# Three of four convolution groups as half-length filters on even and odd columns, with weight moves and residual sums of the tail reordered

### Which function is being tuned?

```python
x = x + attn0(layernorm(x)) + ffn0(layernorm(x))
xn = layernorm(x)
# 128 blocks of 64 x 64 x 16 taps; the 1024 positions are 16 rows of 64, the 256 channels are the "time"
x_unfold = xn.reshape(2, 16, 64, 256)[:, cols].reshape(2, 128 * 64, 256)
o = conv_general_dilated(x_unfold, W, window_strides=(1,), padding=[(15, 0)], feature_group_count=128)
y = zeros.at[:, rows].add(o.reshape(2, 128, 64, 256))
x = x + y + einsum('bsd,od->bso', ternary_quantize(xn), w_rram)
```

### What does the change do?

Group 0 keeps its 16 full products for each batch. For groups 1 to 3 the 16 taps are split into even and odd ones, and the columns into even and odd ones. With E and O the filters of 8 taps, and e and o the even and odd columns, three filters of 8 taps are computed: (E + O) on the odd columns, and E and O each on a difference of neighbouring columns. The first serves both the even and the odd outputs; the others are added to one of them each. One product takes both batches, 2 × 128 columns. VectorE makes the sums of weights (`w_sum`) and the two planes of differences, ScalarE copies the odd columns (`xd`).

Beside it: SyncE moves the weights of groups 2 and 3 only after the last gather has landed; GpSimd zeroes the convolution's padding ahead of its wait for the last expert output and no longer between gathers; ScalarE's square root takes epsilon as its bias in place of an addition on VectorE; and before the last down product TensorE keeps one whole residual sum and two identity products, the rest comes after it.

```diff
--- before.py
+++ after.py
@@ -104,6 +106,8 @@
         w2 = [w.rearrange("p (h j m) -> p h j m", h=2, j=TAPS)
               for w in (kvr0[:, :, :, :, :].rearrange("p a c q t -> p (a c q t)")[:, 0:2 * MW],
                         ring[:, :, :].rearrange("p n w -> p (n w)"), acc[:, 0:2 * MW], acc[:, 2 * MW:4 * MW])]
+        xd = part(BATCH * (NROW // 2) * 3 * HW).rearrange("p (b i q k) -> p b i q k", b=BATCH, i=NROW // 2, q=3)
+        w_sum = part((SUPERS - 1) * MW).rearrange("p (s j m) -> p s j m", s=SUPERS - 1, j=TAPS)
         spare = part(MW).rearrange("p (h j o) -> p h j o", h=2, j=TAPS)
         halved = part(2 * MW).rearrange("p (h j q o) -> p h j q o", h=2, j=TAPS, q=2)
...
@@ -463,6 +470,7 @@
                 if s == 2:
                     for n in range(2):
                         sp.wait_ge(s_ws[n], 64)
+                    sp.wait_ge(s_gy[3], 64)
                 for half in range(2):
                     for col in range(2):
                         sp.dma_start(w2[s][64 * col:64 * col + 64, half, :, :].rearrange("p j m -> p (j m)"),
@@ -556,11 +564,10 @@
                 add_block(n, n % RING, n // RING + 1)
 
             g.wait_ge(s_y, MT)
+            g.memset(xc[:, :, :, 0:KS - 1], 0.0).then_inc(s_zz, 1)
             for n in range(2):
                 g.wait_ge(s_ys[n], 16 * ((MT + 1 - n) // 2 + 1))
             for i in range(NT):
-                if i == 4:
-                    g.memset(xc[:, :, :, 0:KS - 1], 0.0).then_inc(s_zz, 1)
                 g.indirect_dma_start(out=yg[:, i, :], out_offset=None, in_=slots_y,
                                      in_offset=bass.IndirectOffsetOnAxis(ap=pos_i[:, i:i + 1], axis=0))\
                     .then_inc(s_gy[i // 4], 16)
@@ -733,7 +740,8 @@
 
             def root(m):
                 a.wait_ge(s_v1, m + 1)
-                a.activation(ve[:, 4 * m:4 * m + 4], ve[:, 4 * m:4 * m + 4], ACT.Sqrt).then_inc(s_q1, 1)
+                a.activation(ve[:, 4 * m:4 * m + 4], mv[:, 4 * m:4 * m + 4, 1], ACT.Sqrt, bias=eps[:, 0:1])\
+                    .then_inc(s_q1, 1)
 
             for m in range(4):
                 root(m)
@@ -741,6 +749,11 @@
                 for i in (4 * m + 2, 4 * m + 3):
                     a.activation(xc[:, i // 8, i % 8, KS - 1:KS - 1 + C], x1[:, i, :], ACT.Identity,
                                  bias=nmr[:, i:i + 1], scale=rstd[:, i:i + 1]).then_inc(s_lo, 1)
+            a.wait_ge(s_zz, 1)
+            for b in range(BATCH):
+                a.wait_ge(s_ln, (b + 1) * NT // 4)
+                a.wait_ge(s_lo, (b + 1) * NT // 4)
+                a.activation(xd[:, b, :, 2, 0:HW - 1], xc[:, b, :, 1:XW - 1:2], ACT.Copy).then_inc(s_xo2, 1)
             for i in range(NT):
                 a.wait_ge(s_qt, i + 1)
                 a.activation(xqt_r[:, :, col_of(i):col_of(i) + P],
@@ -908,29 +921,36 @@
             for s in range(TAIL, MAYBE):
                 tile(s, s % 2, py_free=s - 1)
 
-            def attend(i):
+            def attend_x(i):
                 t.matmul(eight[i // 2][:, C * (i % 2):C * (i % 2) + C], ident[:, :], x1[:, i, :],
                          start=True, stop=False)
+
+            def attend_t(i):
                 for k in range(KC):
                     mm = t.matmul(eight[i // 2][:, C * (i % 2):C * (i % 2) + C], tr[:, k, col_of(i):col_of(i) + P], wout_sb[:, k, :],
                                   start=False, stop=(k == KC - 1))
                 mm.then_inc(s_at, 1)
+
+            def attend(i):
+                attend_x(i)
+                attend_t(i)
 
             def finish(s):
                 t.wait_ge(s_l1, 16 * 7)
                 t.wait_ge(s_wk, UNIT * 2 * ROUNDS)
                 t.wait_ge(s_h, 2 * s + 1)
                 attend(0)
-                attend(1)
                 turn_h(s, 1)
-                attend(2)
-                attend(3)
+                attend_x(1)
+                attend_x(2)
                 down(s)
-                for i in range(4, MID):
-                    attend(i)
+                attend_t(1)
+                attend_t(2)
                 m = MT - 1 - s
                 if m:
                     skip_counts(t, [(s_xt, s + 2, m), (s_gu, 2 * s + 2, 2 * m), (s_tr, 2 * s + 2, 2 * m), (s_y, s + 1, m)])
+                for i in range(3, MID):
+                    attend(i)
 
             rest(t, lambda s: tile(s, s % 2, py_free=s - 1), finish)
 
@@ -958,18 +978,37 @@
             t.wait_ge(s_ba, NBLK)
 
             cols_of = [t.value_load(scol_i[0:1, s:s + 1], min_val=0, max_val=NROW // 2 - 1) for s in range(SUPERS)]
+
+            def whole(b, s=0):
+
+                for tap in range(KS):
+                    mm = t.matmul(eight[0 if b == 0 else 7][:, 0:C], w2[s][:, tap % 2, tap // 2, :],
+                                  xc[:, b, ds(cols_of[s], 1), tap:tap + C].rearrange("p a u -> p (a u)"),
+                                  start=(tap == 0), stop=(tap == KS - 1))
+                mm.then_inc(s_z1, 1)
+
+            def half_length(out_, w, s, plane):
+
+                for j in range(TAPS):
+                    mm = t.matmul(out_, w[:, j, :],
+                                  xd[:, :, ds(cols_of[s], 1), plane, j:j + HC].rearrange("p b a u -> p b (a u)"),
+                                  start=(j == 0), stop=(j == TAPS - 1))
+                mm.then_inc(s_z1, 1)
+
+            t.wait_ge(s_ws[0], 64)
             for b in range(BATCH):
                 t.wait_ge(s_ln, (b + 1) * NT // 4)
                 t.wait_ge(s_lo, (b + 1) * NT // 4)
                 t.wait_ge(s_a1, (b + 1) * NT // 2)
-                for s in range(SUPERS):
-                    t.wait_ge(s_ws[s], 64)
-                    c = cols_of[s]
-                    for tap in range(KS):
-                        mm = t.matmul(eight[SUPERS * b + s][:, 0:C], w2[s][:, tap % 2, tap // 2, :],
-                                      xc[:, b, ds(c, 1), tap:tap + C].rearrange("p a u -> p (a u)"),
-                                      start=(tap == 0), stop=(tap == KS - 1))
-                    mm.then_inc(s_z1, 1)
+                whole(b)
+            t.wait_ge(s_xo2, BATCH)
+            for s in range(1, SUPERS):
+                t.wait_ge(s_wsum, s)
+                half_length(eight[2 * s][:, 0:C].rearrange("p (b u) -> p b u", b=BATCH), w_sum[:, s - 1], s, 2)
+                t.wait_ge(s_xd, 2 * BATCH)
+                for q in range(2):
+                    half_length(eight[2 * s - 1][:, C * q:C * q + C].rearrange("p (b u) -> p b u", b=BATCH),
+                                w2[s][:, q, :, :], s, q)
 
             many = t.value_load(pairs_i[0:1, 0:1], min_val=0, max_val=NBLK)
             with t.If(many > SUPERS):
@@ -987,7 +1026,7 @@
                     mm.then_inc(s_sp, 1)
 
             t.wait_ge(s_w1, 1)
-            t.wait_ge(s_za, SUPERS)
+            t.wait_ge(s_za, 2 + 2 * (SUPERS - 2))
             for i in range(NT):
                 t.wait_ge(s_xq, i // 8 + 1)
                 if i >= 2:
@@ -1237,6 +1276,14 @@
 
             v.wait_ge(s_q0, 1)
 
+            def weight_sum(s):
+
+                v.wait_ge(s_ws[s], 64)
+                v.tensor_tensor(w_sum[:, s - 1], w2[s][:, 0, :, :], w2[s][:, 1, :, :], ALU.add).then_inc(s_wsum, 1)
+
+            v.wait_ge(s_y, MT)
+            weight_sum(1)
+
             def sums_of(m):
                 v.wait_ge(s_gy[m], 64)
                 v.wait_ge(s_at, 4 * m + 4)
@@ -1251,8 +1298,8 @@
                 step(v, ins)
                 for i in own:
                     ins = v.bn_aggr(mv[:, i, :], stats[:, i, :])
-                step(v, ins)
-                v.tensor_scalar(ve[:, 4 * m:4 * m + 4], mv[:, 4 * m:4 * m + 4, 1], EPS, None, ALU.add).then_inc(s_v1, 1)
+                ins.then_inc(s_v1, 1)
+                v.wait_ge(s_v1, m + 1)
 
             def normalise(m):
                 v.wait_ge(s_q1, m + 1)
@@ -1268,6 +1315,14 @@
                 sums_of(m)
                 normalise(m)
             v.wait_ge(s_ln, NT // 2)
+            v.wait_ge(s_zz, 1)
+            for b in range(BATCH):
+                v.wait_ge(s_lo, 4 * b + 4)
+                evens, odds, nexts = (xc[:, b, :, n:n + XW - 2:2] for n in range(3))
+                for q, own in enumerate((evens, nexts)):
+                    v.tensor_tensor(xd[:, b, :, q, 0:HW - 1], own, odds, ALU.subtract).then_inc(s_xd, 1)
+            for s in range(2, SUPERS):
+                weight_sum(s)
 
             def quantise(b):
 
@@ -1280,19 +1335,38 @@
 
             quantise(0)
 
-            def conv_sums(b):
-
-                for s in range(SUPERS):
-                    r = v.value_load(srow_i[0:1, s:s + 1], min_val=0, max_val=NROW // 2 - 1)
-                    v.wait_ge(s_z1, b * SUPERS + s + 1)
-                    if b or s:
-                        v.wait_ge(s_za, b * SUPERS + s)
-                    rows_ = x1_rows[:, b, ds(r, 1), :].rearrange("p a c -> p (a c)")
-                    v.tensor_tensor(rows_, rows_, eight[SUPERS * b + s][:, 0:C], ALU.add).then_inc(s_za, 1)
-
```

(38 more changed lines are left out.)

### What did one profiled run look like?

One profiled execution on the slowest core, in us unless ns is written; L12 is line 12 of the kernel. 1 busy time (PEld: TensorE's weight loads), 2 busy tenths in 40 slices (PEclk: granted clock), 3 DMA queues, 4 the chain that ended last, 5 costly groups with the idle time before them and its releaser, 6 DMA issues.

```text
span 384.8 us, 6395 instructions
## 1 busy us (share of the span) xinstructions
PE 355.6 (92%) x1500; PEld 255.0 (66%) x1501; DVE 224.1 (58%) x380; ACT 122.9 (32%) x246; POOL 219.8 (57%) x191
## 2 busy tenths in 40 slices
PE   6999939889999999999999999999999259999996
PEld 6897727336665566666566666556688248888886
DVE  3827355599997878979787983212400858040034
ACT  4773207143433525243353432323120122000033
POOL 4933787487878888888888888766005730000000
PEclk9999997899999999999999999999999859999999
DMA  7993233898996666666659967993983310000015
GB/s 262 345 372 124 104 100 105 274 332 272 305 343 187 191 189 180 196 180 194 206 176 345 337 182 211 285 351 111 228 194 96 108 56 2 0 2 0 0 51 171
DMA packets 46792, 70.85 MB, mean 184 GB/s; under 512 B 5424, under 2 KB 24496, under 8 KB 46768
## 3 DMA queue, kind: packets, MB, share of 16 engines
q1 hardware_dynamic: 39904, 61.50, 51.5%
q10 hardware_dynamic: 5328, 4.85, 3.9%
q0 software_dynamic: 1536, 4.20, 3.4%
HBM read 56.76 MB, written 9.57 MB: 172 GB/s over the span
## 4 chain that ended last, share of the span: by engine, by line
PE 84%; another core or an unknown queue 6%; DVE 4%; ACT 3%; DMA 1%; issue 1%; DVEq 0%
PE py L876 16%; PE pg L848 16%; PE pu L848 15%; PE pg L969 4%; PE pt L859 4%; PE pu L969 4%; PE pt L969 4%; PE pg L778 2%; PE pu L778 2%; PE py L969 2%; PE pr L969 2%; PE py L788 2%; PE pt L778 1%; PE pg L952 1%; PE py L867 1%
## 5 line engine op out<-in xcount | busy, mean ns | idle before, releaser
L547 POOL TENSOR_TENSOR acc<-acc,ring 128x512 f32 x128 | 171.4, 1339 | 41.6 <-POOL acc L547 25.5
L848 PE MATMUL pg<-big,xs_t 128*128 x144 | 69.1, 603 | 0.8 <-ACT xs_t L642 0.8
L848 PE MATMUL pu<-big,xs_t 128*128 x144 | 68.2, 596 | 0.0
L876 PE MATMUL py<-big,h_t 128*128 x288 | 65.2, 379 | 0.0
L876 PEld LDWEIGHTS py<-big,h_t 128*128 128x128 f32 x288 | 54.6, 190 | 15.0 <-issue 8.4
L1182 DVE SCALAR_TENSOR_TENSOR th<-th,pu 128x512 f32<-128x512 f32 x36 | 24.6, 684 | 45.5 <-ACT th L653 45.4
L848 PEld LDWEIGHTS pu<-big,xs_t 128*128 128x128 f32 x144 | 27.7, 192 | 35.3 <-issue 35.3
L653 ACT ACTIVATE th<-pg 128x512 f32<-128x512 f32 x36 | 21.5, 598 | 80.3 <-PE pu L848 80.3
L848 PEld LDWEIGHTS pg<-big,xs_t 128*128 128x128 f32 x144 | 24.8, 192 | 18.5 <-issue 18.5
L564 POOL DMA_INDIRECT big<-slots_y,pos_i x16 | 15.4, 960 | 28.7 <-DMA slots_y<-y_sb 24.3
L1159 DVE RECIPROCAL big<-big 128x512 f32<-128x512 f32 x8 | 26.8, 3354 | 0.3
(11 more groups left out here) (264 smaller groups left out, 568.7 us busy)
## 6 DMA issues: line engine op xcount, KB each, us to landing
ring<-blocks SPq DMA_DIRECT2D x128, 256.0 KB, 3.2
big<-x SPq DMA_DIRECT2D x8, 512.0 KB, 6.9
big<-w_g SPq DMA_DIRECT2D x12, 256.0 KB, 4.8
big<-w_u SPq DMA_DIRECT2D x12, 256.0 KB, 5.0
big<-w_d SPq DMA_DIRECT2D x12, 256.0 KB, 5.2
slots_x<-h SPq DMA_DIRECT2D x1, 2688.0 KB, 11.5
xs<-slots_x ACTq DMA_DIRECT2D x19, 128.0 KB, 3.5
slots_y<-y_sb ACTq DMA_DIRECT2D x18, 128.0 KB, 3.0
```

What stands on the lines that cost most here:

```text
L547: g.tensor_tensor(a, a, ring[:, place, :].rearrange("p (j o) -> p j o", j=TAPS), ALU.add)\
L848: mm = t.matmul(dst[:, :], xs_t[:, par, k, :], big[:, ds(e * per_e + (w_at + k * FF + 512 * f), 512)], start=(k == 0), stop=(k == KC - 1))
L876: mm = t.matmul(py[:, 0:C], h_t[:, k, :], big[:, ds(e * per_e + (down_at + k * C), C)], start=(k == 0), stop=(k == KF - 1))
```

### What were the times without the change?

| | us |
|---|---|
| time, median of three runs | 385.44 (384.94 to 386.28) |
| time of the profiled execution | 386.44 |
| its span in the profile | 384.8 |
| TensorE busy (matmul) | 355.6 (92%) |
| TensorE loading weights (overlaps) | 255.0 |
| VectorE busy | 224.1 (58%) |
| ScalarE busy | 122.9 (32%) |
| GpSimd busy | 219.8 (57%) |
| mean granted TensorE clock | 0.973 of full speed |

### Faster or slower?

Run time went down by 3.4%.

The changed kernel takes 371.93 us (median of 9 runs, 371.24 to 374.25) against 385.1 us (10 runs, 384.53 to 386.89): a ratio of 0.9661 with a 95% interval of 0.9637 to 0.9684, 13.2 us less. The time lies in the forecast range; the gain is 3 us short of the forecast 16.5. Runs more than 1.5% above the fastest run of the same kernel count as slow and enter no comparison; here these are two of the four runs of the half-length filters alone.

A forecast was written before the change was run, and what follows sets the result against it. The prediction took TensorE to bound the tail, its eight convolution groups following without a gap. Products 10.4, residual sums 3.0, store 1.5, zeroing and epsilon 0.8, low clock 0.8 sum to 16.5 us: 368.9 us, range 365.0 to 373.5.

The forecast's parts named there:

- forecast range: Whole kernel: predicted time between 365.0 and 373.5 us, around 368.9 us.
- forecast 16.5: Whole kernel: predicted gain in us, 10.4 + 3.0 + 1.5 + 0.8 + 0.8, giving 368.9 us.
- The convolution's products: Six of eight convolution groups: 96 products become 72 of the same width, 24 fewer at 0.43 us, 10.4 us off.
- strongest other way: Convolution: two-batch operand streams at half speed, nine half filters take 6.91 us each, 31 us more, 400 us; slower 0.02.
- The earlier start: Ahead of the convolution: residual sums 3.0, store 1.5, zeroing and epsilon 0.8 us; 5.3 us counted.
- the residual sums behind the last down product: Around the last transposes: only two identity products stay ahead of the last down product, which starts 3.0 us earlier.
- the store without weight moves in flight: From the last store's issue to the first gather, 5.9 us before: weight moves come after the gathers, estimated 1.5 us off.
- the zeroing and epsilon: Ahead of the convolution: zeroing that leaves the gathers and the four epsilon steps give some 0.8 us more.
- It runs beside 14 us of whole convolutions, so I count nothing: Preparation (subtractions, weight sums, copies): about 1.2 us per operation, hidden beside the whole convolutions, no cost counted.
- nearly idle: Convolution in the tail: VectorE and ScalarE have almost nothing to do while TensorE bounds the time.
- A shorter TensorE pause may give back up to 1 of the first group's 2.0 us of low clock: Start of the convolution's first group: less time lost to low clock, up to 1 us, counted as 0.8.

The follow-up runs named there:

- half-length filters alone: Kernel before with only the 8-tap filters and their preparation; weight moves, zeroing, residual sums and epsilon unchanged: 373.76 and 375.97 us against 383.55; two slow runs 379.38 and 380.72.
- regrouped tail alone: Kernel before with only later weight moves, earlier zeroing, residual sums after the last down product, epsilon as a bias: 378.26 us (4 runs), ratio 0.9835.

### Why was the prediction right, and its gain 3 us too high?

**Main cause: 13.2 us less, by 24 fewer convolution products (10.4 us) and a convolution that starts 8.2 us earlier, less 5.2 us that the new order of the groups costs.** Each part was run by itself: the half-length filters alone took 373.8 and 376.0 us in two runs and the regrouped tail alone 378.3 us, each against 383.6, and both together 371.9 against 385.1. So neither part alone brings the whole.

**The convolution's products: right to the decimal.** The forecast took 24 products of 0.43 us off, 10.4 us. In the trace after, nine half-length filters take 31.11 us (323.46 to 354.57); at the full groups' 6.91 us, six would take 41.46. A moving operand of two batches with 128 columns each costs what 256 adjacent columns cost, so the strongest other way (such an operand at half speed, 400 us) did not happen.

**The earlier start: right in mechanism, too small.** The forecast counted 5.3 us: 3.0 for the residual sums behind the last down product, 1.5 for the store without weight moves in flight, 0.8 for the zeroing and epsilon. The trace shows 3.7, 3.3 and 1.3 up to the first convolution product, less 0.2 on the way to the store: 8.2 us. The residual sums were sized rightly: 0.7 of their 3.7 us is a pause of TensorE inside the first of them (0.76 us before, 0.06 after), which took 0.06 to 1.32 us over the eight kernels traced, in either order. The term that was mis-sized is the store: with the moves in flight the first gather comes 5.6 to 5.9 us after its issue, without them 2.6. With the moves alone put back early the kernel lost 3.2 us. The page of before held a cue to the size: the median over all such stores was 3.0 us from issue to landing. The zeroing and epsilon gave little where it counts: from the first gather to the end of batch 1's normalisation, which releases the second whole group, it is 31.44 us before and 31.36 after. With them the traced kernels lie between 31.15 and 31.36 us, without them at 31.44 and 31.81.

**"It runs beside 14 us of whole convolutions, so I count nothing": the step that failed.** This was said of the preparation (differences, copies, weight sums), and the preparation itself is free. But the two whole groups are not one stretch of 14 us that follows without a gap, and VectorE, which the forecast called nearly idle, was busy beside the first of them. Three lines of before show it: the busy times beside the first group (VectorE 6.45 of 9.00 us, with batch 1's normalisation), in the timeline ScalarE's last tiles of batch 1, and in the chain of waits the first two groups that want batch 1:

```profile
312.20:321.20 9.00, 8.95 (x33) 7.59 (x34) 6.45 (x26) 1.30 (x3) 0.00 (x0) 0.80 0.05 15
...
321.90 1.10 ACT L742 ACTIVATE big<-big,nmr,rstd 128x256 f32<-128x256 f32 x2 [0.44 <-DVE nmr L1261]
...
341.93 13.82 PE pt L969 x64
```

The old order had four groups of batch 0, so that batch 1 was wanted only at 341.9 us (312.25 + 8.95 + 3 × 6.91), although ScalarE had normalised it by 323.0 us. The new order has one group of batch 0 and then needs batch 1. From there VectorE, with ScalarE's last two tiles behind it, and not TensorE, sets the time: the second whole group (group 0 of batch 1) starts at 314.61 us, when batch 1 is normalised, 2.30 us after the first one ended. This could be read from the trace of before: batch 1 ready at 323.0 us, less the forecast 5.3 us of earlier start, is 317.7 us; plus 6.91 us for the second group, 31.1 for the filters and 15.2 to the end gives a span of 370.9 us. That this is close to the measured 369.8 is partly luck: batch 1 was ready 3.3 us earlier than that, and the second group took 1.95 us longer.

**"A shorter TensorE pause may give back up to 1 of the first group's 2.0 us of low clock": it gave back nothing.** TensorE paused 3.8 us ahead of the first group in place of 11.5, and the group took 9.92 us in place of 8.95. Nor do the other kernels show a shorter pause paying: with the regrouped tail alone 4.3 us of pause went with 8.86 us, with the weight moves put back early 8.8 us with 8.57, with the residual sums in the order of before 8.8 us with 10.22. In the changed kernel this loss costs no time of its own, since the second group would have waited for batch 1 all the same. The second group's loss does: after the pause of 2.3 us it started at half clock and took 8.86 us in place of 6.91. With the second group computed on batch 0, so that nothing stood ahead of it, it took 6.91 us and the kernel 369.0 us. The length of a pause did not tell its price: with the filters alone 2.53 us of pause ahead of the same group, and with the weight moves put back early 1.54 us, left it at 7.17 us. What decides it stays open.

**The sum.** From the first convolution product to the last, 10.4 us of products, less 3.3 until batch 1 is ready (2.3 of wait and the 1.0 by which the first group was slower), less 1.9 of low clock in the second group, is 5.2 us, against 11.2 forecast for the same stretch (10.4, and 0.8 for the low clock). With the 8.2 us of earlier start that makes 13.3 us, the difference of the spans without the body's 1.7 us. The two errors, 6.0 us too much and 2.9 too little, partly cancel.

**Open.** VectorE stood still for 2.8 us between its second and third part of the normalisation, just as the last gathers ran, and the kernel before shows 3.1 us inside the third part. By these numbers the second group would not have waited without it (2.8 us against a wait of 2.30); no run here took it away. What ends the pause is not named by the traces.

### What carries over to other kernels?

When work is merged over two batches, ask when the second batch is ready: the merge moves its deadline forward, here from 341.9 us to the end of the first group, and a producer that was off the path comes onto it. A store that another engine waits for should not share the queues with bulk moves that nobody needs yet: with the one wait that holds them back taken out, the first gather came 3.0 us later after the store and the kernel took 3.2 us longer. And work that feeds a chain of other engines (the last down product) goes ahead of work that TensorE only has to have done in the end.

### What had not been expected of the hardware

In the stretch where the last four gathers run and land, engines stand still without a release that the trace names. The clearest sign is the run with useless products ahead of the convolution: fifteen products with no wait between them, which the program gives TensorE one after the other, and pauses of 0.72, 3.23, 1.04 and 0.35 us in which TensorE issued nothing. VectorE paused for 2.5 us in that kernel in the same stretch. A likely suspect is the loading of code, but the trace of that kernel shows no packet of an instruction queue there (DMA queues from 294 to 308 us; packets, MB, share of 16 engines' time):

```profile
q0 software_dynamic: 432, 1.18, 28.9%
q1 hardware_dynamic: 60, 0.25, 8.6%
```

The Trainium skill, "Runtime: NRT & Kernel Launch", Instruction fetch mechanics, says that the sequencer fetches its code through a DMA queue of its own and that crossing a block is mostly hidden; the rows above give no sign that a fetch made these pauses, and the same trace does record one packet on each of two instruction queues soon after, between 310 and 316 us. Nor does a fixed place in VectorE's code: the changed kernel and the one with the early moves have the same code on VectorE, and its long pause came ahead of the third part's sums in the one and behind them in the other. The cause stays open.
